# Windowed paged attention in couples of batches: full-array products together, quarter-array products together

## The diff under test

A step now takes a couple of two batches. TensorE first makes the products of the full array: the transposes of the keys of the couple ahead, the ranks and the product with Wo where they fall due, and the transposes of the probabilities of both batches of an earlier couple, into a bank each. The products in quarters of the array follow: the values of one batch, the scores of both batches of the couple ahead, the values of the other batch. The scores of a couple lie side by side in one pair of banks, and there is no second pair: the scores of a couple wait until all four masks of the couple before have been read from there, and the semaphore counts them by couples. The buffers of masked scores and probabilities in SBUF and of the copied, turned probabilities become four instead of two, and the ranks get a bank of their own. VectorE's step is: the four masks, the copies of the next keys, the small work of the router, one reciprocal for both batches, four divisions. ScalarE's is: the exponentials of one batch, two copies of turned probabilities, the exponentials of the other. Gathers of keys and values are issued four couples ahead (those of the cache) and three (those of the written blocks). The arithmetic is the same.

```diff
@@ -316,18 +316,19 @@
...
-        sc = [work[:, 8192 + k * 2 * NK:8192 + (k + 1) * 2 * NK] for k in range(2)]
-        pr = [work[:, 8848 + k * 2 * NK:8848 + (k + 1) * 2 * NK] for k in range(2)]
-        mn, sm, ri = ([work[:, 9504 + k * 8 + j * 4:9506 + k * 8 + j * 4] for j in range(2)] for k in range(3))
+        sc = [work[:, 5456 + k * 2 * NK:5456 + (k + 1) * 2 * NK] for k in range(4)]
+        pr = [work[:, 6768 + k * 2 * NK:6768 + (k + 1) * 2 * NK] for k in range(4)]
+        mn, sm, ri = ([work[:, 8080 + k * 8 + j * 4:8084 + k * 8 + j * 4] for j in range(2)] for k in range(3))
...
+        pt = [work[0:KP, 8192 + k * 512:8704 + k * 512] for k in range(4)]
         ot = [route[:, 1280 + k * 256:1536 + k * 256] for k in range(2)]
         qb = [cosine[:, k * 256:k * 256 + 256] for k in range(2)]
...
+        kbank, sbank, tbank, rbank, vbank = bank[0], bank[1:3], bank[3:5], bank[5], bank[6:8]
+        NC = B // 2
         s4_in = sems("kv_rows_in", RING)
         s4_qb = sems("att_q_in", 2)
         s4_pen = sems("att_penalty_in", 4)
@@ -564,16 +565,15 @@
...
-            for s in range(B + 20):
-                i = s // 2 - 3 + RING
-                if s % 2 == 0 and RING <= i < B // 2:
-                    cached(i)
-                if s % 2 == 1 and RING <= i - 1 < B // 2:
-                    wait(pool, s4_pv, min(s - 4, B))
-                    written(i - 1)
-                if s % 8 in (6, 0) and s >= 22:
-                    wait(pool, s4_tp, min(s - 2, B))
-                    scatter_tile(2 * ((s - 22) // 8) + (s % 8 == 0))
+            for s in range(4, NC + 12):
+                if s + 4 < NC:
+                    cached(s + 4)
+                if RING <= s + 3 < NC:
+                    pool.wait_ge(s4_kt, s + 2)
+                    written(s + 3)
+                if s >= 14 and s % 4 in (2, 3):
+                    wait(pool, s4_s, min(s + 2, NC))
+                    scatter_tile(2 * ((s - 14) // 4) + s % 4 - 2)
@@ -669,27 +669,36 @@
...
+
+            def exponentials(st, q):
+
+                k = 2 * (st.slot() % 2) + q
+                act.wait_ge(s4_ttr, 4 * st.s + 2 * q + 2)
+                if q == 0:
+                    wait(act, s4_pn, st.s - 1)
+                for g in range(2):
+                    act.activation(pr[k][:, g * NK:g * NK + NK], sc[k][:, g * NK:g * NK + NK], ACT.Exp,
+                                   bias=mn[k // 2][:, 2 * q + g:2 * q + g + 1], scale=-1.0,
+                                   accum_out=sm[k // 2][:, 2 * q + g:2 * q + g + 1]).then_inc(s4_ex, 1)
+
+            for st in skewed(act, NC, 8, 1, 8):
+                if st.q % 2 == 1 and st.has(-5):
+                    tile, t = 4 * st.turn(-5) + st.slot(-5) // 2, st.slot(-5) // 2 % 2
                     act.wait_ge(s4_pv, BT * (tile + 1))
                     act.activation(ot[t], vbank[t][:, 0:D], ACT.Copy).then_inc(s4_oc, 1)
-                if st.q % 4 == 1 and st.has(-9):
-                    tile, t = 2 * st.turn(-9) + st.slot(-9) // 4, st.slot(-9) // 4
+                if st.has(0):
+                    exponentials(st, 0)
+                if st.has(-2):
+                    wait(act, s4_pv, 2 * st.s - 6)
+                    for q in range(2):
+                        act.wait_ge(s4_tp, 2 * st.s - 3 + q)
+                        act.activation(pt[2 * (st.slot(-2) % 2) + q], tbank[q][0:KP, :], ACT.Copy).then_inc(s4_tpc, 1)
+                if st.has(0):
+                    exponentials(st, 1)
+                if st.q % 2 == 0 and st.has(-6):
+                    tile, t = 4 * st.turn(-6) + st.slot(-6) // 2, st.slot(-6) // 2 % 2
                     act.wait_ge(s4_w, tile + 1)
                     act.activation(col(rows, tile * RW, D), vbank[t][:, D:2 * D], ACT.Copy).then_inc(s4_wc, 1)
-                if st.has(2):
-                    q = st.slot(2) % 2
-                    act.wait_ge(s4_ttr, 2 * (st.s + 3))
-                    wait(act, s4_pn, st.s + 1)
-                    for g in range(2):
-                        act.activation(pr[q][:, g * NK:g * NK + NK], sc[q][:, g * NK:g * NK + NK], ACT.Exp,
-                                       bias=mn[q][:, g:g + 1], scale=-1.0, accum_out=sm[q][:, g:g + 1]).then_inc(s4_ex, 1)
@@ -875,74 +884,81 @@
...
-                pe.matmul(kbank[:, 448:448 + 2 * E1], c("before"), onehot1, start=True, stop=False)
-                pe.matmul(kbank[:, 448 + E1:448 + 2 * E1], c("ones"), onehot1[:, 0:E1], start=False, stop=True)
+                wait(pe, s4_rr, g)
+                pe.matmul(rbank[:, 0:2 * E1], c("before"), onehot1, start=True, stop=False)
+                pe.matmul(rbank[:, E1:2 * E1], c("ones"), onehot1[:, 0:E1], start=False, stop=True)
                 for i in range(2):
-                    mm = pe.matmul(kbank[:, 464:464 + E1], c("ones"), onehot1[:, i * E1:i * E1 + E1],
+                    mm = pe.matmul(rbank[:, 16:16 + E1], c("ones"), onehot1[:, i * E1:i * E1 + E1],
...
-            for st in skewed(pe, B, 16, 4, 19):
-                if st.q % 2 == 0 and st.has(4):
-                    q, pair = st.slot(4), 8 * st.turn(4) + st.slot(4) // 2
-                    pe.wait_ge(s4_in[q // 2], 32 * st.turn(4) + 32)
-                    wait(pe, s4_ktc, pair)
-                    if st.q % 8 == 4 and st.has(-20):
-                        pe.wait_ge(s4_rr, 2 * st.turn(-20) + st.slot(-20) // 8 + 1)
-                    if st.q % 8 == 2 and st.has(-18):
-                        group_ranks(2 * st.turn(-18) + st.slot(-18) // 8)
+            for st in skewed(pe, NC, 8, 1, 13):
+                if st.has(1):
+                    q = st.slot(1)
+                    pe.wait_ge(s4_in[q], 32 * st.turn(1) + 32)
+                    wait(pe, s4_ktc, st.s + 1)
                     for r in range(QR):
-                        mm = pe.transpose(kbank[:, r * KP:r * KP + KP], kv[q // 2][0:KP, r * 256:r * 256 + KW], ident[0:KP, 0:KP])
+                        mm = pe.transpose(kbank[:, r * KP:r * KP + KP], kv[q][0:KP, r * 256:r * 256 + KW], ident[0:KP, 0:KP])
                     mm.then_inc(s4_kt, 1)
-                elif st.q % 8 == 2 and st.has(-18):
-                    pe.wait_ge(s4_ktc, B // 2)
-                    pe.wait_ge(s4_rr, (st.s - 18) // 8)
-                    group_ranks((st.s - 18) // 8)
-                if st.has(3):
-                    q, set_ = st.slot(3), st.slot(3) % 2
-                    t, tile, pair = q // 4 % 2, 4 * st.turn(3) + q // 4, 8 * st.turn(3) + q // 2
-                    pe.wait_ge(s4_ktc, pair + 1)
-                    if q % 4 == 0:
-                        pe.wait_ge(s4_qb[t], 16 * (2 * st.turn(3) + q // 8) + 16)
-                    wait(pe, s4_ttr, 2 * (st.s + 2))
-                    for g in range(G):
-                        p0 = HD * g
-                        mm = pe.matmul(sbank[set_][g // 2][64 * (g % 2):64 * (g % 2) + 64, 0:NK],
-                                       qb[t][p0:p0 + HD, q % 4 * 64:q % 4 * 64 + 64],
-                                       kt[q // 2 % 2][p0:p0 + HD, (q % 2) * NK:(q % 2) * NK + NK], start=True, stop=True)
-                    mm.then_inc(s4_s, 1)
-                if st.q % 4 == 0 and st.has(-8):
-                    tile, t = 4 * st.turn(-8) + st.slot(-8) // 4, st.slot(-8) // 4 % 2
+                if st.q % 4 == 0 and st.has(-12):
+                    group_ranks(2 * st.turn(-12) + st.slot(-12) // 4)
+                if st.q % 2 == 0 and st.has(-6):
+                    tile, t = 4 * st.turn(-6) + st.slot(-6) // 2, st.slot(-6) // 2 % 2
                     pe.wait_ge(s4_oc, tile + 1)
                     for h in range(2):
                         mm = pe.matmul(vbank[t][:, D:2 * D], ot[t][:, h * P:h * P + P], wo_sb[:, h * D:h * D + D],
                                        start=(h == 0), stop=(h == 1))
                     mm.then_inc(s4_w, 1)
                 if st.has(-2):
-                    q, couple = st.slot(-2), st.slot(-2) // 2 % 4
-                    pe.wait_ge(s4_pn, st.s - q % 2)
-                    wait(pe, s4_tpc, st.s - 2)
+                    pe.wait_ge(s4_pn, st.s - 1)
                     if st.has(-3):
-                        wait(pe, s4_pv, st.s - 3)
-                    if st.has(-3) and st.slot(-3) % 4 == 0:
-                        wait(pe, s4_wc, 4 * st.turn(-3) + st.slot(-3) // 4 - 1)
-                    for r in range(QR):
-                        mm = pe.transpose(tbank[0:KP, r * P:r * P + P],
-                                          pn[couple][:, (q % 2) * 512 + r * P:(q % 2) * 512 + r * P + KP], ident)
-                    mm.then_inc(s4_tp, 1)
-                if st.has(-3):
-                    q, t, tile = st.slot(-3), st.slot(-3) // 4 % 2, 4 * st.turn(-3) + st.slot(-3) // 4
-                    if not st.has(-2):
-                        pe.wait_ge(s4_tpc, st.s - 2)
-                        pe.wait_ge(s4_pv, st.s - 3)
+                        wait(pe, s4_pv, 2 * st.s - 6)
+                    if st.has(-3) and st.slot(-3) % 2 == 0:
```

(136 more changed lines are left out.)

## The program it belongs to

```python
def _L1_cond_ref(x, Wq, Wk, Wv, Wo, ..., k_blocks, v_blocks, block_tables, kv_lens):   # B=128, T=32, D=256
    q, k, v = ...                        # projections, RMS norm, rotary position; 8 query heads, 4 K/V groups of 32
    k_blocks = k_blocks.at[blk, :, off, :].set(k.transpose(0, 2, 1, 3))
    v_blocks = v_blocks.at[blk, :, off, :].set(v.transpose(0, 2, 1, 3))
    k_all = k_blocks[block_tables]...    # the keys and values of a batch, through its block table
    v_all = v_blocks[block_tables]...
    scores = jnp.einsum('bghtd,bgsd->bghts', qg, k_all) * SCALE
    allowed = (kpos[None, None, :] <= pos[:, :, None]) & (kpos[None, None, :] > pos[:, :, None] - WINDOW)
    p = jax.nn.softmax(jnp.where(allowed[:, None, None, :, :], scores, -jnp.inf), axis=-1)
    o = jnp.einsum('bghts,bgsd->bghtd', p, v_all)
    return jnp.einsum('bto,do->btd', o.transpose(...).reshape(Bx, Tx, H * HD), Wo)

x = x + _L0_ffn_ref(_L0_cond_ref(x, ...), ...)               # 8 experts, 2 of them for each token
x = x + _L1_ffn_ref(_L1_cond_ref(x, ...), w_router, w_fc, w_proj)   # attention, then 1 of 2 experts
```

## Baseline

| | |
|---|---|
| median of 3 runs | 1004.51 us (1003.05 to 1004.56) |
| profiled execution: its time, its span | 1010.92 us, 1009.0 us |
| busy share of the span: PE, DVE, ACT, GpSimd (POOL) | 86%, 60%, 42%, 43% |
| chain that ended last: PE, DVE, DMA, issue | 67%, 12%, 10%, 6% |

### Profiler output for the unedited kernel

One profiled execution on the slowest core, in us unless ns is written; L12 is line 12 of the kernel. 1 busy time (PEld: TensorE's weight loads), 2 busy tenths in 40 slices (PEclk: granted clock), 3 DMA queues, 4 the chain that ended last, 5 costly groups with the idle time before them and its releaser, 6 DMA issues.

```text
span 1009.0 us, 28469 instructions
## 1 busy us (share of the span) xinstructions
PE 864.3 (86%) x9102; PEld 658.5 (65%) x9102; DVE 601.2 (60%) x2374; ACT 419.2 (42%) x1293; POOL 432.0 (43%) x454
## 2 busy tenths in 40 slices
PE   4789879999576775089999999999949999999996
PEld 2446858888232232057777777777739999999995
DVE  6528946787499999354778787777812222222221
ACT  2332013333143333044767767676713333333331
POOL 0105155554577772532555556555222232323332
PEclk9985889999799889555999999999968999999998
DMA  6983855556754441242455555555235565656560
GB/s 169 333 318 142 257 167 163 160 164 145 251 167 144 138 145 54 79 118 74 123 148 145 144 137 144 139 142 155 73 130 167 187 216 184 210 180 213 190 205 36
DMA packets 103851, 162.87 MB, mean 161 GB/s; under 512 B 29129, under 2 KB 83963, under 8 KB 98224
## 3 DMA queue, kind: packets, MB, share of 16 engines
q1 hardware_dynamic: 66768, 85.55, 26.4%
q0 software_dynamic: 32208, 68.36, 24.0%
q10 hardware_dynamic: 4800, 7.96, 2.5%
HBM read 151.92 MB, written 41.75 MB: 192 GB/s over the span
## 4 chain that ended last, share of the span: by engine, by line
PE 67%; DVE 12%; DMA 10%; issue 6%; POOL 1%; ACT 1%; DVEq 1%; SPq 0%; POOLq 0%; ACTq 0%
PE bank L958 12%; PE bank L969 11%; PE bank L930 8%; PE bank L942 7%; PE bank L831 6%; PE bank L910 6%; DMA work<-in_x 4%; PE bank L918 4%; PE bank L895 3%; PE bank L823 3%; DVE work L1162 2%; DVE work L1341 2%; DVE work L1338 2%; PE bank L839 2%; POOL work L478 1%
## 5 line engine op out<-in xcount | busy, mean ns | idle before, releaser
L1430 DVE TENSOR_TENSOR work<-bank,work 128x512 f32<-128x512 f32 x66 | 45.6, 691 | 167.1 <-ACT work L708 167.1
L958 PE MATMUL bank<-work,experts 128*128 128x128 f32 x1056 | 130.8, 278 | 0.5 <-ACT work L700 0.5
L958 PEld LDWEIGHTS bank<-work,experts 128*128 128x128 f32 x1056 | 127.8, 195 | 2.5 <-ACT work L700 0.9
L969 PE MATMUL bank<-experts,work 128*128 x528 | 124.6, 379 | 0.0
L691 ACT ACTIVATE work<-work 128x164 f32<-128x164 f32 x256 | 107.7, 425 | 22.1 <-DVE work L1418 22.0
L478 POOL DMA_INDIRECT kvring<-in_cache,read_i x64 | 64.5, 1007 | 101.2 <-DMA kvring<-in_cache,read_i 35.1
L677 ACT ACTIVATE wqkv_sb<-bank 105x512 f32<-105x512 f32 x128 | 75.7, 591 | 75.4 <-PE bank L930 74.6
L482 POOL DMA_INDIRECT out_x<-work x33 | 33.5, 1016 | 164.6 <-DVE work L1442 158.9
L969 PEld LDWEIGHTS bank<-experts,work 128*128 128x128 f32 x528 | 95.4, 190 | 10.3
L478 POOL DMA_INDIRECT work<-y_rows,index_work x72 | 68.1, 945 | 69.7 <-PE bank L839 46.5
L930 PE MATMUL bank<-cst,work 128*105 128x128 f32 x512 | 90.3, 302 | 1.1 <-ACT wqkv_sb L677 1.1
(11 more groups left out here) (244 smaller groups left out, 1596.6 us busy)
## 6 DMA issues: line engine op xcount, KB each, us to landing
experts<-in_fc SPq DMA_DIRECT2D x33, 1024.0 KB, 5.2
work<-cst SPq DMA_DIRECT2D x128, 82.0 KB
slots_out<-work SPq DMA_DIRECT2D x72, 128.0 KB, 2.3
work<-in_x SPq DMA_DIRECT2D x64, 128.0 KB, 3.3
written_blocks<-kvring POOLq DMA_DIRECT2D x3, 2048.0 KB, 7.6
slots_in<-fill ACTq DMA_DIRECT2D x1, 4257.0 KB, 22.4
work<-slots_in SPq DMA_DIRECT2D x33, 129.0 KB, 5.1
y_rows<-rows SPq DMA_DIRECT2D x8, 512.0 KB, 5.0
```

Source lines behind the costliest of these rows:

```text
L958: mm = pe.matmul(bank[1 + n][:, k * P:k * P + P], fc_s[tile % 2][:, h * H1 + n * 512 + k * P:h * H1 + n * 512 + k * P + P], yst[tile % 2][ ...
L969: mm = pe.matmul(bank[5 + tile % 2][:, 0:D], av[n][:, k * P:k * P + P], proj_v[:, (4 * n + k) * D:][:, bass.ds(expert, D)], start=(n == 0 ...
```

## Forecast, written ahead of the run

TensorE, busy 199.40 of 200 us, was taken to set the attention's pace. 1004.5 - 22 (array changes) + 7 (waits, filling, draining) gave about 989 us, set to 987 for fewer full-to-quarter changes; range 974 to 1003.

## On the chip

The edit saved 3.0% of the run time.

The changed kernel takes 975.16 us (median, 971.9 to 977.48) against 1004.87 us: a ratio of 0.970, with a 95% interval from 0.9681 to 0.9719, so 29.7 us less.

The account below looks back on a forecast made before the run.

Parts of the forecast that it names:

- The step of 0.17 us: TensorE, transposes and Wo: each change from quarter to full array costs 0.17 us; four go per four batches, 22 us.
- the other changes, from full array to quarters: TensorE in the attention: these changes also become fewer, taking the forecast from about 989 to 987 us.
- The waits that were put against it: Attention, single pair of score banks: some 0.1 us lost per couple, 1 us for filling and draining, 7 us back.
- VectorE's masks: Between two couples' scores: four masks and two key copies, near 2.4 us with handovers, against TensorE's 2.55 us.
- The slower outcome that was feared: VectorE late to the masks: each couple's scores wait 0.5 us more, 32 us, about 1019 us; slower had chance 0.13.

## Looking back

### Why the prediction was right, and where its sum was not

The prediction said 987 us, in a range from 974 to 1003, and faster: TensorE sets the pace of the attention, each change of its array from quarters to full costs 0.17 us, four such changes per four batches go (22 us), and about 7 us are given back to waits. The kernel took 975.16 us against 1004.87. The mechanism was right, but the range held by 1.2 us only: the sum lacked two gains, some 10 us at the scores and some 7 us of clock. The second of them was not foreseen in any form.

**The main cause is the order of TensorE's work: fewer changes of the shape in which its array is used.** Before, two batches went through seven stretches of unlike shape (keys, scores, transposes, values, scores, transposes, values); now they go through four (keys with Wo and transposes, values, scores, values). Two runs show that the order costs by itself, with couples and buffers left as they were. With one change to full array put back into each couple of the changed kernel, the transposes moved took 0.62 instead of 0.44 us and the kernel 987.3 us, 12 more than the 975.2 of the changed kernel. With the transposes and Wo put ahead of the scores in the kernel before, batch by batch as it was, it took 998.3 us against 1007.1. The Trainium skill, "TensorEngine Tiling (Array Packing)", Key Properties, states that changing the tiling mode drains the engine. The traces agree as far as they price it: 0.17 us where transposes or Wo follow products in quarters, 0.16 us where scores follow anything but scores. Three stretches fewer in each couple at that price are the 0.5 us by which its pieces became shorter. In the rows the first weight load behind scores starts only with its product, behind a full-array product 0.21 us ahead of it; whether the load or the drain makes the cost stays open.

**The size of that term was too small.** The step of 0.17 us, four times per four batches (0.68 us), was right: 3 x 0.17 at the transposes, and 1.06 to 0.89 us at Wo. What it left out is the scores: a batch's scores took 0.44 us alone, and two batches' take 0.72 us together, 0.16 us less for each couple, another 0.33 us per four batches. The prediction allowed 2 us in all for the other changes, from full array to quarters; by the pieces of the scores it is 32 x 0.33 = 10.6 us. And it is no matter of full array to quarters alone: the scores took 0.44 us behind keys (full array) and behind values (quarters) alike. By the pieces of the chain of waits, the work of four batches thus fell by 1.0 us, some 32 us over 128 batches. No run took the scores apart alone; this part is read from the pieces.

**The waits that were put against it came, but not from where they were expected.** A couple takes 4.12 us in the steady stretch against 4.48, 0.36 us less; the pieces alone would give 0.5 us less. So 0.14 us of each couple is lost anew, 9 us in all, where 0.1 us a couple was forecast. The forecast named VectorE's masks, which have a single pair of score banks. VectorE is not on the chain of the changed kernel, and TensorE is idle in only 2.8 of the 180 us from 500 to 680 us, 1.57 of them in one wait for a gather. The rest is in groups that take longer in some couples: transposes up to 1.12 us instead of 0.88, and scores such as these, of the two batches of one couple:

```profile
608.72 0.44 PE bank L954 x8
609.16 0.03 issue
609.19 0.51 PE bank L954 x8
```

They take 0.98 us instead of 0.72. The changed kernel has TensorE wait, between the scores of the two batches, for the end of the first batch's values; by the profile this held the weight loads of the scores 10 times between 500 and 680 us, in 44 couples. What holds the transposes no row names. The slower outcome that was feared, 0.5 us of waiting for masks in each couple, did not come.

**About 7 us of the 29.7 are put down to the clock, which the prediction did not count.** 64 x 0.36 = 23 us is what the steady order gives, and at like clocks the kernels differ by about that, 22 us by their medians: the kernel before took 996.6 to 999.3 us in the five executions with a mean granted clock of 0.923 to 0.925, the changed kernel 971.9 to 977.9 us at 0.921 to 0.925. But most executions of the kernel before have a lower mean clock, and about 1005 us; the 7 us are this difference, and no run isolates them. The profiles show where: at the start of the attention the granted clock is 0.50, the lower of the two levels, 1.2 GHz; in one execution of the same kernel it was up 13 us after the first key transposes, in another after 48 us, with TensorE busy almost without a gap in the last 39 of them, and the stage was 275.9 us long in the one and 291.1 us in the other. The changed kernel had it up after 14 us in its profile, and a mean of 0.921 or more in all of ten executions. The Trainium skill, "TensorE: Matmul & The Clock Gate", Part 1, states that the warm-up of one kernel varies from run to run; the traces agree, with 13 and 48 us for the same program. The Trainium skill, in the same part, puts its cost at under 1% of a typical kernel; here the stage differs by 15.2 us, 1.5% of the kernel, and the measurement decides. Why the changed order gets the clock earlier stays open: with the transposes ahead of the scores in single batches the mean granted clock stayed at 0.912 to 0.917, and ten products ahead of the attention in the kernel before raised it, but it was back at the lower level 4 us after they ended, in which TensorE had 0.58 us of work.

### What to carry to other kernels

On an engine that is busy all the time, look at how long the same group of products takes behind different neighbours: 0.61 against 0.44 us for the same transposes was the whole argument, and it held when one such change was put back. Collect work of one array shape from several independent items, until the buffers or the other engines' order set the limit; when a group moves, look through the in-order engines that take its result, since ScalarE's copies in the wrong order made the same move cost 31 us here instead of about 12. Before a difference of 1% is explained, compare the granted clock of the executions.

### What the runs showed of the hardware that was not expected

- Going from quarter to full array costs 0.17 us of TensorE time behind scores (32 x 64 quarters) and behind values (41 x 32) alike, when transposes of probabilities follow; two groups of scores in a row save 0.16 us against two apart. The transposes of keys behind values take 0.51 us against 0.42 behind the ranks, only 0.09 more; but what stands behind the ranks is itself later by 0.08 us (Wo 0.97 behind them, 0.89 behind keys), so by estimate the keys pay 0.17 us as well.
- A wait inside a run of products of one shape cost no less than a change of shape: scores parted by 0.03 us of waiting took 0.44 + 0.51 us, where unparted they took 0.72.
- TensorE was at half clock for 39 us (440 to 479 us) while its busy share was nearly 100%; in another execution of the same program the clock was up 13 us after the first key transposes.
- A clock raised ahead of a stage, by ten products whose stretch had 0.77 on the mean, was gone 4 us after them, with 0.58 us of work in between, and came back some 30 us later (435 to 466 us).
